# ScalarE's order in the front, the fourth shared block and the lightning weights, in a two-layer kernel on one core

**Trace summary.** One profiled execution on the slowest core, in us unless ns is written; L12 is line 12 of the kernel. 1 busy time (PEld: TensorE's weight loads), 2 busy tenths in 40 slices (PEclk: granted clock), 3 DMA queues, 4 the chain that ended last, 5 costly groups with the idle time before them and its releaser, 6 DMA issues. The chain is left out here.

```text
span 1330.0 us, 18866 instructions
## 1 busy us (share of the span) xinstructions
PE 1036.9 (78%) x6999; PEld 609.7 (46%) x6999; DVE 785.7 (59%) x1275; ACT 564.0 (42%) x902; POOL 151.3 (11%) x125
## 2 busy tenths in 40 slices
PE   0026568887644988888999999679989989976998
PEld 0026457776533533334555555233635445542443
DVE  6897786774766345762222221286776767376995
ACT  5864555444656565452222223353011111106774
POOL 0000033554100000002111110212020000000000
PEclk9987788888855989899999999898998999997999
DMA  6412223213297665356788786937232221012665
GB/s 254 182 55 80 78 74 89 81 48 104 88 253 210 197 203 194 112 178 157 176 181 183 177 176 136 326 84 245 49 103 56 63 65 51 15 48 52 136 128 129
DMA packets 214983, 173.38 MB, mean 130 GB/s; under 512 B 171312, under 2 KB 171696, under 8 KB 214384
## 3 DMA queue, kind: packets, MB, share of 16 engines
q1 hardware_dynamic: 201728, 126.30, 36.5%
q10 hardware_dynamic: 7488, 27.27, 6.1%
q0 software_dynamic: 5680, 18.62, 5.1%
HBM read 100.78 MB, written 25.95 MB: 95 GB/s over the span
## 5 line engine op out<-in xcount | busy, mean ns | idle before, releaser
L626 PE MATMUL fr_ps<-mo_experts,mo_xT 128*128 x936 | 147.6, 315 | 3.7 <-DMA mo_xT<-mo_xg 3.7
L511 PE MATMUL fr_ps<-at_xT,at_W 128*128 128x256 f16 x1152 | 137.7, 284 | 3.4 <-DMA at_xT<-at_xr 3.0
L511 PEld LDWEIGHTS fr_ps<-at_xT,at_W 128*128 128x128 f16 x1152 | 116.5, 102 | 22.2 <-issue 3.3
L626 PEld LDWEIGHTS fr_ps<-mo_experts,mo_xT 128*128 128x128 f16 x936 | 91.9, 98 | 58.4 <-issue 4.5
L100 PE MATMUL fr_ps<-xn,shared_weights 128*128 128x512 f16 (+1 forms) x432 | 103.4, 399 | 12.2 <-ACT mo_si L889 9.4
L1373 DVE SCALAR_TENSOR_TENSOR mo_sir<-fr_ps,mo_expert_factors,mo_sir 128x352 f32<-128x352 f32 x39 | 22.8, 584 | 151.8 <-PE fr_ps L626 151.8
L484 PE MATMUL fr_ps<-s_G,s_E 128*64 128x64 f32 x1024 | 49.7, 280 | 66.5 <-DVE s_E L1042 66.5
L1764 PE MATMUL li_ps<-li_px,li_W 128*128 128x512 f16 x384 | 88.9, 395 | 8.6 <-ACT li_qk L1568 8.6
L460 POOL DMA_INDIRECT mo_xg<-x_rows,mo_lst x39 | 37.0, 949 | 428.8 <-DVE mo_experts L1119 260.7
L639 PE MATMUL fr_ps<-mo_experts,mo_hT 128*128 (+1 forms) x351 | 82.0, 379 | 0.8 <-DMA mo_hT<-mo_hdr 0.8
L484 PEld LDWEIGHTS fr_ps<-s_G,s_E 128*64 128x64 f32 x1024 | 47.1, 188 | 70.0 <-DVE s_E L1042 68.7
(11 more groups left out here) (326 smaller groups left out, 1913.8 us busy)
## 6 DMA issues: line engine op xcount, KB each, us to landing
mo_wn<-in_mo_wn ACTq DMA_DIRECT2D x26, 512.0 KB, 4.1
mo_raw<-in_mo_e SPq DMA_DIRECT2D x32, 352.0 KB, 3.8
tile_rows<-mo_y SPq DMA_DIRECT2D x39, 256.0 KB, 2.6
ffn_weights<-in_ff_w ACTq DMA_DIRECT2D x16, 512.0 KB, 4.3
li_fw<-in_ff_w SPq DMA_DIRECT2D x32, 256.0 KB, 2.7
mo_raw<-in_mo_e SPq DMA_DIRECT2D x16, 384.0 KB, 3.8
mo_wn_early<-in_mo_wn ACTq DMA_DIRECT2D x10, 512.0 KB, 7.1
shared_weights<-mo_shared_parts SPq DMA_DIRECT2D x1, 4352.0 KB, 17.6
```

The source lines that it names most:

```text
L511: mm = t_.matmul(dst, W[:, m, a, kc, fc * P:fc * P + P], x[:, b, kc], start=(kc + n == 0), stop=(kc == QD - 1 and n == 2), skip_group_chec ...
L626: mm = t_.matmul(bank, xTr[i % 3][:, a, kc], AR[:, bass.ds(e, 1), b, f].squeeze(1), start=(kc + n == 0), stop=(kc == QD - 1 and n == 2))
```

**Timings so far.**

| stretch of the trace, us | what runs | length, us | PE busy | DVE busy | ACT busy | PEclk |
|---|---|---|---|---|---|---|
| 0 to 80 | tables, norms | 80 | 0.2 | 63.2 | 59.8 | 1.00 |
| 80 to 119 | first two pairs | 39 | 18.1 | 34.0 | 14.1 | 0.65 |
| 119 to 309 | pairs | 190 | 139.8 | 139.7 | 101.5 | 0.84 |
| 309 to 350 | last products | 41 | 37.3 | 21.1 | 25.7 | 0.88 |
| 350 to 429 | turning into rows | 79 | 27.7 | 52.9 | 44.9 | 0.61 |
| 429 to 590 | most of the 18 shared slots (the last ends at 608.3) | 161 | 140.6 | 86.3 | 84.5 | 0.92 |
| 590 to 840 | last slots, routed tiles | 250 | 241.1 | 53.7 | 78.2 | 0.99 |
| 840 to 900 | lightning: fourth shared block, weights | 60 | 44.4 | 36.5 | 26.8 | 0.91 |
| 900 to 990 | lightning: projections, block 0 | 90 | 88.0 | 63.8 | 17.0 | 0.95 |

**Computes.**

```python
h = _L0_tok_ref(x, L0_tok_log_dt, L0_tok_log_w_real, L0_tok_w_imag, 512)   # sum of 64 damped waves for each feature
h = h + _L0_attn_ref(_layernorm(h), L0_attn_W, L0_attn_b)                  # q, k, v; norms and sums over the tokens
h = h + _L0_ffn_ref(_layernorm(h), Wr, Wg, Wu, Wd, Wsg, Wsu, Wsd)          # 8 experts, 2 for a token, and a shared expert
h = h + _L1_attn_ref(_layernorm(h), w_qkv, b_qkv, w_out, b_out)            # lightning attention in chunks of 128
h = h + _L1_ffn_ref(_layernorm(h), w1, w2)                                 # ternary weights, 8-bit activations
...
shared_out = jnp.einsum('bsf,df->bsd', sg * su, Wsd)      # sg = silu(x Wsg), su = x Wsu, for every token
...
return routed_out + shared_out
```

**Change tried.** In the front ScalarE squares ten pieces instead of sixteen before the pairs, and the last two pairs get five each instead of two. A pair's deviation (`pair_std`) and its rounding (`pair_high`) move from behind the next pair's first copies to the place ahead of them. In the turning stage `scale_q` runs one tile earlier, and the load of all shared weights (4352 KB) is issued by ScalarE instead of SyncE. All four blocks of the shared expert are computed in the front, in 24 slots, with the 48 expert pieces spread over 19 of them instead of 15; the fourth block's sums go to memory like the others'. The lightning weights are loaded at routed tiles 2 to 4, squared at 6 to 8 and split at 12 to 15. The lightning stage then has neither the shared block nor the weights; it begins with combining, and its tiles lie elsewhere in memory.

```diff
-SLOTS = 18
+SLOTS = 24
...
-        a = (16, 18, 22, 26, 30, 34, 38, 40, 42)
+        a = (10, 12, 16, 20, 24, 28, 32, 37, 42)
         return range(a[i], a[i + 1]) if i < NPAIR else range(0)
...
     def slot_pieces(s):
 
-        a = [min(max(round(48 * (q - 2) / 15), 0), 48) for q in (s, s + 1)]
+        a = [min(max(round(48 * (q - 2) / 19), 0), 48) for q in (s, s + 1)]
         return range(NSW + a[0], NSW + a[1])
...
-            sp.dma_start(SW[:], swt[:]).then_inc(s_sc, 16)
...
 
             def stored(t):
                 sp.wait_ge(s_sev, t + 1)
...
-            for s in range(2, 17):
-                if s in (8, 13):
-                    stored((s - 8) // 5)
+            for s in range(2, 21):
+                if s in (8, 14, 20):
...
+                if 2 <= i < 5:
+                    sp.wait_ge(s_dn, SLOTS)
+                    sp.dma_start(lraw[i - 2][:], lw_d[:, :, (i - 2) * D:(i - 1) * D]).then_inc(s_lr[i - 2], 16)
...
+                if i == 9:
+                    pe.wait_ge(s_lq, 3)
+                    t_.matmul(ps[:, 5, 0:3], ones[:], lsc[:, 0], start=True, stop=True).then_inc(s_lq, 1)
...
-            for j in range(5):
+            for j in range(2):
                 norm(j)
...
-            for j in range(5, 10):
+            for j in range(2, 4):
                 norm(j)
             for q in range(6):
                 wave(0, q)
-                norm(10 + q)
-            act.wait_ge(s_nq, 16)
+                norm(4 + q)
...
-                if 1 <= i <= NPAIR:
-                    pair_std(i - 1)
-                    pair_high(i - 1)
-                if i in (2, 3):
-                    wave(1, 2 * i - 2)
-                    wave(1, 2 * i - 1)
                 if i == NPAIR:
...
-                    for j in todo[0:1]:
+                    for j in todo[0:2]:
...
-                for j in todo[1 if i >= 2 else 0:3]:
+                for j in todo[2 if i >= 2 else 0:3]:
                     norm(j)
+                if i < NPAIR:
+                    pair_std(i)
+                    pair_high(i)
+                if i in (1, 2):
+                    wave(1, 2 * i)
+                    wave(1, 2 * i + 1)
                 if 1 <= i <= NPAIR:
                     take_qkv(i - 1, 0)
...
             scale_q(0, (0, 1, 2, 3))
+            act.wait_ge(s_lo, NSW)
+            act.dma_start(SW[:], swt[:]).then_inc(s_sc, 16)
             copy_h(0)
...
-                if n // 2 + 1 < B and n < NT:
-                    scale_q(n // 2 + 1, (0, 1) if n % 2 == 0 else (2, 3))
+                c, fcs = (n // 2 + 1, (2, 3)) if n % 2 == 0 else ((n + 3) // 2, (0, 1))
+                if n == 0:
+                    fcs = (0, 1, 2, 3)
+                if c < B and n < NT:
...
+                if 6 <= i < 9:
+                    m = i - 6
+                    act.wait_ge(s_lr[m], 16)
+                    act.wait_ge(s_dn, SLOTS)
+                    act.wait_ge(s_lq, m)
+                    junk = lW[0][:].rearrange("p s q f -> p (s q f)").bitcast(F32).rearrange("p (q f) -> p q f", q=QD)
+                    a.activation(junk, lraw[m][:], ACT.Square, accum_out=lsc[:, 0, m:m + 1]).then_inc(s_lq, 1)
+                if i == 10:
+                    act.wait_ge(s_lq, 4)
+                    a.activation(lsc[:, 0], ps[:, 5, 0:3], ACT.Sqrt, scale=float(D)).then_inc(s_lq, 1)
+                if 12 <= i < 15:
+                    m = i - 12
+                    act.wait_ge(s_lq, 11)
+                    if m:
+                        act.wait_ge(s_ll, m)
+                    a.activation(lW[m][:, 0], lraw[m][:], ACT.Copy, scale=lsc[:, 1, m:m + 1]).then_inc(s_lh, 1)
                 if i >= LATE:
...
+                if i == 11:
+                    dve.wait_ge(s_lq, 5)
+                    wide = Steps(dve, s_lq, 5)
+                    wn3, ws3, dq3 = (lsc[:, k] for k in range(3))
+                    wide.link(v.tensor_scalar(wn3, wn3, 2.0 ** -40, 2.0 ** 60, ALU.max, ALU.min))
+                    wide.link(v.tensor_scalar(wn3.bitcast(I32), wn3.bitcast(I32), power, None, ALU.bitwise_and))
+                    wide.link(v.reciprocal(ws3, wn3))
+                    wide.link(v.tensor_scalar(ws3.bitcast(I32), ws3.bitcast(I32), power, None, ALU.bitwise_and))
+                    wide.link(v.tensor_scalar(dq3, wn3, 1.0 / (WS * XS), None, ALU.mult))
+                    wide.link(v.tensor_scalar(ws3, ws3, WS, None, ALU.mult))
+                if 13 <= i < 16:
+                    m = i - 13
+                    dve.wait_ge(s_lh, m + 1)
+                    flat, hi, lo = (x.rearrange("p q f -> p (q f)") for x in (lraw[m][:], lW[m][:, 0], lW[m][:, 1]))
+                    v.scalar_tensor_tensor(out=lo, in0=flat, scalar=lsc[:, 1, m:m + 1], in1=hi, op0=ALU.mult, op1=ALU.subtract).then_inc(s_ll, 1)
             dve.wait_ge(s_fq, 16)
...
-            slot(0)
-            for m in range(3):
-                act.wait_ge(s_raw[m], 16)
-                junk = W[:, m].rearrange("p s q f -> p (s q f)").bitcast(F32).rearrange("p (q f) -> p q f", q=QD)
-                a.activation(junk, raw[m], ACT.Square, accum_out=wn[:, m:m + 1]).then_inc(s_wc, 1)
-            slot(1)
-            slot(2)
-            act.wait_ge(s_wc, WC)
-            a.activation(wn[:], av[:, 0, 0:3], ACT.Sqrt, scale=float(D)).then_inc(s_wc, 1)
-            slot(3)
-            act.wait_ge(s_wc, WC + 7)
-            for m in range(2):
-                a.activation(W[:, m, 0], raw[m], ACT.Copy, scale=ws[:, m:m + 1]).then_inc(s_wh, 1)
             roots(0)
-            slot(4)
-            high(0)
-            high(1)
-            a.activation(W[:, 2, 0], raw[2], ACT.Copy, scale=ws[:, 2:3]).then_inc(s_wh, 1)
-            high(2)
-            high(3)
-            slot(5)
+            for n in range(TT):
+                high(n)
...
-            slot(0)
-            combine(0)
-            slot(1)
-            combine(1)
-            slot(2)
-            combine(2)
-            combine(3)
-            dve.wait_ge(s_wc, WC + 1)
...
+
+            for n in range(TT):
+                combine(n)
             dve.wait_ge(s_bi, 3 * 16)
             invert(0)
-            norm(0)
-            norm(1)
-            low(2)
-            norm(2)
-            norm(3)
-            slot(5)
-            dve.wait_ge(s_dn, CH)
-            for i in range(TT):
-                n = 3 * TT + i
-                dve.wait_ge(s_hl[NTB - 1], 16)
-                cc.link(v.scalar_tensor_tensor(out=hk[:, n], in0=acc[:, i], scalar=kdn[:, 0:1], in1=hk[:, n], op0=ALU.mult, op1=ALU.add))
-            assert cc.n == N_ACC
+            for n in range(TT):
+                norm(n)
             for t in range(NTB):
...
-            def down(c):
-                pe.wait_ge(s_hd, c + 1)
-                shared_down(nc, SW, hd[:, c % 2], acc, c).then_inc(s_dn, 1)
-
-            for c in range(CH):
-                if c:
-                    pe.wait_ge(s_si, c)
-                shared_products(nc, SW, parts, ps, c, 0).then_inc(s_g, 1)
-                if c:
-                    pe.wait_ge(s_hf, c)
-                shared_products(nc, SW, parts, ps, c, 1).then_inc(s_u, 1)
-                if c:
-                    down(c - 1)
-                if c == 2:
-                    pe.wait_ge(s_wc, WC - 1)
-                    nc.tensor.matmul(av[:, 0, 0:3], ones[:], wn[:], start=True, stop=True).then_inc(s_wc, 1)
-            down(CH - 1)
-
```

More of the change, by code:

```diff
@@ L153, in parts_of, with front_stage @@
     return xn[:].rearrange("p t q f -> p t (q f)").bitcast(FP16).rearrange("p t (s q f) -> p t s q f", s=2, q=QD)
-def front_stage(nc, hS, parts, ones, eps, finv, frs, lg, keep, dram, prm, xri, cst, w_d, b_d, wr_d, wn_d, fw_d, e_d, s_d, id_d, tri_d, triu_d, iota_d, tok_d):
+def front_stage(nc, hS, parts, ones, eps, finv, frs, lg, keep, li, dram, prm, xri, cst, w_d, b_d, wr_d, wn_d, fw_d, e_d, s_d, lw_d, id_d, tri_d, triu_d, iota_d, tok_d):
     x_d, h_d, sh_d, y_d = dram
     gates, pos, kdn, kup, ksi, SW = keep
+    lraw, lW, lsc = li
     sem = Sems(nc)
@@ L227, in front_stage @@
     si, hf, hd = at(nc, "mo_si", 203776, [P, TB]), at(nc, "mo_hf", 205824, [P, TB]), at(nc, "mo_hd", 207872, [P, 2, 2, TB], FP16)
-    sums = [at(nc, f"mo_sums{t}", 126976 + 8192 * t, [P, 4, D]) for t in range(3)]
+    sums = [at(nc, f"mo_sums{t}", 126976 + 8192 * t, [P, 4, D]) for t in range(NTB)]
     sc = Room(nc, "ro_", region[6])
@@ L269, in front_stage @@
     s_lo = sem("mo_weights_low")
-    s_si, s_g, s_u2, s_hf, s_hh, s_hd, s_dn, s_sev, s_sst = (sem("mo_" + n) for n in (
-        "silu_ready", "gate_ready", "up_ready", "hidden_full", "hidden_high", "hidden_ready", "block_summed", "block_copied", "block_stored"))
+    s_si, s_g, s_u2, s_hf, s_hh, s_hd, s_dn, s_sev = (sem("mo_" + n) for n in (
+        "silu_ready", "gate_ready", "up_ready", "hidden_full", "hidden_high", "hidden_ready", "block_summed", "block_copied"))
+    s_sst = [sem(f"mo_block_stored{t}") for t in range(NTB)]
```

(74 more changed lines are left out.)

55 lines of the change are left out of this document (8 added, 47 removed).

**Outcome.** The edit saved 4.0% of the run time.

The changed kernel took 1278.22 us (median of 4 runs, 1275.37 to 1281.05), beside 1332.37 us (1330.74 to 1336.24) of the kernel before in the same comparison: a ratio of 0.9597 [0.9578, 0.9616]. The profiled execution took 1277.24 us, with a span of 1275.5 us.

The account below looks back on a forecast made before the run. The prediction took VectorE, waiting 57.2 us for ScalarE's deviation, to bound the front's pair loop. Its terms, -40 - 7 - 9 + 33 - 30 + 4 = -49, gave 1284 us, range 1262 to 1308.

Parts of the forecast that it names:

- The pairs: Front's pair loop: deviation and rounding ahead of the copies take a pair from about 30.6 to 23 to 25 us, about -40.
- Fewer squares ahead of the first sine: Front's start: fewer norms shorten the 3.95 us wait before the first sine and start the tables earlier, about -7 us.
- The turning stage: Scalings one tile earlier and the shared load off the row stores' queue shrink the 9.35 and 4 us stalls: about -9.
- Six more slots: Front: six added slots cost 49 us, expert pieces spread over more slots give back about 16, so +33.
- The lightning start: Lightning stage's start: without shared block and weights, about 27 us from first combine to first projection, about -30.
- The loads beside the routed tiles: Routed tiles: three 1 MB loads share the queue with the turns, +4 us.
- The strongest case against: Loop held by TensorE and GpSimd (-12), slots +55, start only -20, loads 12: about 1352 us; slower had 0.04.

Follow-up runs that it names:

- the whole order: The kernel before with only ScalarE's new order (squares, deviation and rounding, scalings), fourth block and lightning weights not moved: 1271.58 us, ratio 0.9551; repeated 1274.21 us, 0.9535.

**Why the prediction was right, and where a step of it missed.**

The forecast was 1284 us, from 1333; the kernel took 1278.22, a ratio of 0.9597 [0.9578, 0.9616]. That the sum came within 6 us is in part luck, since misses of its terms, from -6.7 to +5.2 us, cancelled.

**The main cause.** In the front stage's pairs of steps VectorE waited 57.2 us, in seven pairs, for a square root (the deviation) on ScalarE. In ScalarE's program it stood behind the copies of the earlier pair's q, k and v, a norm and the next pair's first copy: in one pair the statistics were ready at 225.43 us and the root of them started at 233.02. With the deviation, the rounding and the few sine steps behind them moved ahead of the copies, and nothing else changed, the kernel takes 1281.36 us instead of 1330.88 (ratio 0.9631 [0.9598, 0.9663]), VectorE's wait falls to 6.6 us, and a pair takes 22.0 us instead of about 30.6. That is 49.5 us, nearly all that the whole change gains. ScalarE was nowhere near full in the pairs (141 us busy in 270); its order held the others up. Which of the deviation and the rounding mattered was not separated; VectorE's wait was for the deviation.

**The pairs: right, and for the reason given.** Forecast: -40 us, a pair at 23 to 25 us, near what VectorE itself needs. The whole change measured -41.5. The order of deviation and rounding alone measured -50.0, with a pair at 22.0 us of which VectorE is busy 21.4, so VectorE's own work is the floor, as argued. TensorE was idle 32.9 us less and busy 17.1 us less with the same matmuls, at a granted clock of 0.93 after 0.82. The term for the pairs had counted no clock; no run shows what the clock alone was worth.

**Fewer squares ahead of the first sine: this step failed as a net gain.** Forecast: -7 us from waiting less before the tables. The start did become 7.7 us shorter. But the squares moved into the pairs, where ScalarE's copies stand behind them: with the whole order and no other part of the change the pairs took 227.6 us, and 219.7 with the squares left in place. That the pairs still came out near -40 was luck: the gain from the order was 10 us larger than forecast, and the squares, charged at nothing, took 7.9 of it. Work moved out of one stage has to be charged where it lands.

**The turning stage: short by a third, one of two reasons wrong.** Forecast: -9 us, by scalings one tile earlier and by taking the large shared load out of the queue of the row stores. Measured: -12.9. ScalarE's waits for VectorE's statistics fell from 19.6 to 5.2 us, and TensorE's for the scaled rows from 48.7 to 36.6; its stalls of about 4 us became stalls of about 2. The queue did nothing. ScalarE waited 5.5 us for a row store before, 6.1 us with the load on its own queue, and 6.5 us with the new order and the load left on SyncE, where the stage took 66.8 us beside 66.3. TensorE's stall of 9.35 us, which should have shrunk for that reason, still measures 8.52. The Trainium skill says in "DMA: Bandwidth & Descriptors", section "Issuing engines are not separate DMA queues", that transfers started by the scalar, sync or gpsimd engine run on the same 16 DMA engines and interleave whichever engine started them; the three waits of this store agree with that.

**Six more slots: right mechanism, term too large.** The fourth block's six slots went into the front. Forecast: +49 for the products, -16 for expert pieces spread over more slots, +33 in all. Measured: +26.3. The spreading is confirmed: with the pieces put back into 15 of the 24 slots the stage took 221.0 us instead of 205.4, which is 15.6 us, and ScalarE's wait for expert loads rose from 22.9 to 51.3 us. The 49 were too many: without the spreading six more slots cost 41.9 us, because TensorE's busy time grew by 44.3 (granted clock 0.96 after 0.93) and its idle time fell by 2.4.

**The lightning start: right direction, mis-sized.** Forecast: 27 us from the first combine to the first projection, -30 in all. Measured: 35.4 us and -25.0. The missing term is in SyncE's queue: three 1 MB loads of rows stand right ahead of block 0's four turns (transposes by DMA), the turns take 16.86 us, and ScalarE waits 11.05 us and VectorE 9.68 us behind them. With these loads put behind the turns, the turns took 7.83 us, the first combine to the first projection took 26.1 us, as forecast, and TensorE waited 39.42 us for the first turns instead of 48.74. But the kernel took 1281.26 us, no less, because block 1's statistics came no earlier (the deviation that needs them ran at 865.05 us, after 865.54) and TensorE then waited 9.10 us for them instead of 1.82. With the mask and the output weights moved behind block 1's rows as well, TensorE's wait became 12.56 us behind block 1's turns, and the time was 1283.57. In each of the three orders, loads of several MB stood ahead of something that the next step needed; another division of these loads was not run.

**Left out: the rest.** The stretch from the first projection to the end grew by 5.2 us, which was not forecast. TensorE's busy time there is the same (383.4 us before, 382.9 after), so it is idle time: 42.2 us before, 47.9 after. Waits for ScalarE's q and k copies make up 3.8 us of it (8.6 to 12.4). With the new order and without the move the same waits were 8.3 us and the stretch took 425.3, beside 425.6 before, so they come with the move; no run removed them, and which part of the move makes them stays open. The loads beside the routed tiles cost 1.1 us where 4 were forecast.

**The move as a whole.** The forecast's own terms for the fourth block and the lightning weights (+33 - 30 + 4) said that they lose 7 us. The runs agree: the new order without the move took 1274.21 us, ratio 0.9535 [0.951, 0.9561], an interval wholly below that of the whole change. The cost is 4 to 8 us, by the medians and by the ratios. The strongest case against, 1352 us, needed the pairs to gain only 12 us because TensorE and GpSimd held them; TensorE's idle time in the pairs, 74.9 us, was not its own, and with the order alone the pairs got 50.0 us shorter, with GpSimd busy 88.5 of the 219.7 us that they then took.

**What to carry to other kernels.**

When the busiest engine waits again and again for a short result of an engine that is half idle, look at what stands ahead of that result in the idle engine's program before making anything faster: here a reordering without any work removed gave 3.7%. Work that is moved out of one stage, or a large load that is moved in a queue, has to be followed to where it lands; the squares gave 7.6 us and took 7.9, and two reorderings of the loads shortened one wait and lengthened another. A block moved into a stage that TensorE fills is paid there, and its old stage gives back only what its other chains did not need anyway: here the front paid 26.3 us for the shared block and the lightning stage gave back 25.0, though TensorE's busy time in the old stage fell from 54.0 to 0.3 us.

**What the runs showed of the hardware.**

The granted clock was part of the price of waiting. In the pairs of the kernel before, one step of 64 matmuls right behind a wait of 5.70 us took 3.73 us, at a granted clock of 0.50 of full speed; the next, behind 9.5 us of products, took 2.13 us at 1.00. TensorE's timeline there:

```profile
214.90 3.73 PE L484 MATMUL fr_ps<-s_G,s_E 128*64 128x64 f32 x64 [5.70 <-DVE s_E L1042]
...
229.81 2.13 PE L484 MATMUL fr_ps<-s_G,s_E 128*64 128x64 f32 x64
```

With the deviation moved ahead of the copies alone, the mean granted clock of the pairs rose from 0.82 to 0.93 of full speed, and the same matmuls took 177.71 us instead of 194.84, while the stage got 50.0 us shorter.

A load of 4352 KB issued by ScalarE instead of SyncE left the wait for a row store at 6.1 us, beside 5.5 before and 6.5 with the new order and the load on SyncE. What stood ahead in one queue did matter: four turns of 128x512 fp16 tiles took 7.83 us of SyncE's queue without a load right ahead of them, 16.86 us behind three loads of 1 MB, and 19.62 us behind loads of 3 and 1 MB.
